# Attention scores in one PSUM region instead of two, with a third transposed-score bank and a second output bank

## The edit

Phase 1 uses the region PA alone, for every half of every query tile. PB's first bank becomes a third bank for the transposed scores of phase 2, and its second bank takes the sums and the broadcast reciprocals, which were in PF. PE2 and PF become two output banks, one for even groups and one for odd groups. The product with V runs two key chunks behind the exponentials instead of one, with six `ptb` buffers in place of four. Several waits that are repeated in every tile or key chunk are now given once.

```diff
-    ptb = [al(f"ptb{i}", [128, 512], BF16, offset=S0 + i * 1024) for i in range(4)]
+    ptb = [al(f"ptb{i}", [128, 512], BF16, offset=S0 + i * 1024) for i in range(6)]
...
-    regs = [dict(ap=PA, free_v=VT_V, free_a=VT_A), dict(ap=PB, free_v=VT_V, free_a=VT_A)]
-    reg_i = [0]
-    stbank = [dict(ap=PC, exp=0), dict(ap=PD, exp=0)]
-    NPB = 4
-    pbuf_user = [0] * NPB
+    reg = dict(ap=PA, free_v=VT_V, free_a=VT_A)
+    stbank = [dict(ap=PC[:, :], exp=0), dict(ap=PD[:, :], exp=0),
+              dict(ap=PB[:, 0:512], exp=0)]
+    sums_ap = PB[:, 512:1024]
+    NPB = 6
+    pbuf_user = [0] * 6
     nmxT_used = [0, 0]
     bcast_used = [0, 0]
-    pv_free0 = [0]
+    pvbank = [dict(ap=PE2, free=0), dict(ap=PF, free=0)]
     bc_last = [0]
-    bc_ev0 = [0, 0]
...
-                vparts = []
-                lastr = None
-                for (off, wd) in halves:
-                    r = regs[reg_i[0] % 2]
-                    reg_i[0] += 1
-                    lastr = r
+                cix = 8
+                vm = 0
+                for hi, (off, wd) in enumerate(halves):
                     nmm = (wd + 511) // 512
                     for m in range(nmm):
                         k0 = off + m * 512
                         n = min(512, off + wd - k0)
                         wts = ()
                         if m == 0:
-                            wts = (("sQL%d" % qp, qhist[tb]), ("sKV", KVTOT),
-                                   ("sT", VT_T), ("sC", CTOT),
-                                   ("sV", r["free_v"]), ("sA", r["free_a"]))
+                            wts = (("sV", reg["free_v"]), ("sA", reg["free_a"]))
+                            if hi == 0 and qtl == 0 and hg == 0:
+                                wts = wts + (("sQL%d" % qp, qhist[tb]), ("sKV", KVTOT),
+                                             ("sT", VT_T), ("sC", CTOT))
                         do("tensor", lambda e, hg=hg, qtl=qtl, H=H, k0=k0, n=n,
-                           a=r["ap"], off=off, qp=qp: e.matmul(
-                               a[:, k0 - off: k0 - off + n],
+                           off=off, qp=qp: e.matmul(
+                               PA[:, k0 - off: k0 - off + n],
                                q_sb[qp][:, hg * 512 + qtl * 128: hg * 512 + (qtl + 1) * 128],
                                k_sb[:, H * S + k0: H * S + k0 + n],
                                start=True, stop=True),
                            inc="sT" if m == nmm - 1 else None, waits=wts)
                     pe_sc = cnt("sT")
-                    cix = 8 + (qtl % 2) * 2
-                    dst = 12 + gp * 4 + qtl if False else 0
-                    vm = do("vector", lambda e, a=r["ap"], wd=wd, cix=cix, nh=len(vparts):
-                            e.reduce_max(stats[:, cix + nh:cix + nh + 1], a[:, 0:wd],
-                                         axis=AX.X, negate=True),
+                    if hi == 0:
+                        vm = do("vector", lambda e, wd=wd, cix=cix: e.reduce_max(
+                            stats[:, cix:cix + 1], PA[:, 0:wd], axis=AX.X, negate=True),
                             inc="sV", waits=(("sT", pe_sc),))
-                    vparts.append((cix + len(vparts), vm))
-                    r["free_v"] = vm
-                if len(vparts) == 2:
-                    vm = do("vector", lambda e, c0=vparts[0][0], c1=vparts[1][0]:
-                            e.tensor_tensor(stats[:, c0:c0 + 1], stats[:, c0:c0 + 1],
-                                            stats[:, c1:c1 + 1], op=ALU.min),
-                            inc="sV", waits=(("sV", vparts[1][1]),))
-                c0 = vparts[0][0]
-                vc = do("vector", lambda e, c0=c0, gp=gp, qtl=qtl: e.tensor_copy(
-                    nmx_bf[:, gp * 4 + qtl:gp * 4 + qtl + 1], stats[:, c0:c0 + 1]),
+                    else:
+                        vm2 = do("vector", lambda e, wd=wd, cix=cix: e.reduce_max(
+                            stats[:, cix + 1:cix + 2], PA[:, 0:wd], axis=AX.X,
+                            negate=True), inc="sV", waits=(("sT", pe_sc),))
+                        vm = do("vector", lambda e, cix=cix: e.tensor_tensor(
+                            stats[:, cix:cix + 1], stats[:, cix:cix + 1],
+                            stats[:, cix + 1:cix + 2], op=ALU.min),
+                            inc="sV", waits=(("sV", vm2),))
+                    reg["free_v"] = vm
+                vc = do("vector", lambda e, cix=cix, gp=gp, qtl=qtl: e.tensor_copy(
+                    nmx_bf[:, gp * 4 + qtl:gp * 4 + qtl + 1], stats[:, cix:cix + 1]),
                     inc="sV", waits=(("sV", vm),))
-                do("tensor", lambda e, a=lastr["ap"], gp=gp, qtl=qtl: e.matmul(
-                    a[0:1, 896:1024],
+                do("tensor", lambda e, gp=gp, qtl=qtl: e.matmul(
+                    PA[0:1, 896:1024],
                     nmx_bf[:, gp * 4 + qtl:gp * 4 + qtl + 1], ident[:, :],
                     start=True, stop=True),
                    inc="sT", waits=(("sV", vc), ("sT", nmxT_used[gp])))
                 pe_tr = cnt("sT")
-                ev = do("scalar", lambda e, a=lastr["ap"], gp=gp, qtl=qtl: CP(
-                    e, nmxT_sb[gp][0:1, qtl * 128:(qtl + 1) * 128], a[0:1, 896:1024]),
+                ev = do("scalar", lambda e, gp=gp, qtl=qtl: CP(
+                    e, nmxT_sb[gp][0:1, qtl * 128:(qtl + 1) * 128], PA[0:1, 896:1024]),
                     inc="sA", waits=(("sT", pe_tr),))
-                lastr["free_a"] = ev
+                reg["free_a"] = ev
                 nmx_evs.append(ev)
             nmx_ready = nmx_evs[-1]
 
-            def mk_ph2(tb=tb, hg=hg, H=H, gp=gp, sp=sp, qp=qp, nmx_ready=nmx_ready):
+            def mk_ph2(tb=tb, hg=hg, H=H, gp=gp, sp=sp, qp=qp, nmx_ready=nmx_ready,
+                       gidx=tb * NQH + hg):
                 nkc = tb * 4 + 4
+                pvb = pvbank[gidx % 2]
                 pend_pv = []
 
                 def emit_pv(kc, pb, j0, cw):
-                    wpv = (("sA", stbank[kc % 2]["exp"]),)
+                    wpv = (("sA", stbank[kc % 3]["exp"]),)
                     if kc == 0:
-                        wpv = wpv + (("sV", pv_free0[0]), ("sA", bc_last[0]),
-                                     ("sV", CONSTV))
-                    do("tensor", lambda e, kc=kc, H=H, pb=pb, j0=j0, cw=cw, nkc=nkc:
-                       e.matmul(PE2[:, j0 * 128: j0 * 128 + cw],
-                                vtm[:, kc * 1024 + H * 128: kc * 1024 + (H + 1) * 128],
-                                ptb[pb][:, j0 * 128: j0 * 128 + cw],
-                                start=(kc == 0), stop=(kc == nkc - 1)),
+                        wpv = wpv + (("sV", pvb["free"]), ("sA", bc_last[0]))
+                    do("tensor", lambda e, kc=kc, H=H, pb=pb, j0=j0, cw=cw, nkc=nkc,
+                       a=pvb["ap"]: e.matmul(
+                           a[:, j0 * 128: j0 * 128 + cw],
+                           vtm[:, kc * 1024 + H * 128: kc * 1024 + (H + 1) * 128],
+                           ptb[pb][:, j0 * 128: j0 * 128 + cw],
+                           start=(kc == 0), stop=(kc == nkc - 1)),
                        inc=None, waits=wpv)
                     do("tensor", lambda e, kc=kc, pb=pb, j0=j0, cw=cw, nkc=nkc:
-                       e.matmul(PF[0:1, j0 * 128: j0 * 128 + cw], ones_bf1[:, 0:1],
+                       e.matmul(sums_ap[0:1, j0 * 128: j0 * 128 + cw], ones_bf1[:, 0:1],
                                 ptb[pb][:, j0 * 128: j0 * 128 + cw],
                                 start=(kc == 0), stop=(kc == nkc - 1)),
                        inc="sT")
...
-                    bk = stbank[kc % 2]
+                    bk = stbank[kc % 3]
                     pb = kc % NPB
-                    wts = (("sA", nmx_ready), ("sV", CONSTV))
+                    wts = ()
+                    if kc == 0:
+                        wts = (("sA", nmx_ready), ("sV", CONSTV))
                     if bk["exp"]:
                         wts = wts + (("sA", bk["exp"]),)
                     do("tensor", lambda e, kc=kc, j0=j0, cw=cw, H=H, hg=hg, qp=qp,
...
                                                 bias=0.0, scale=1.0),
                                    inc="sA", waits=wex)
                     pend_pv.append((kc, pb, j0, cw))
-                    if len(pend_pv) > 1:
+                    if len(pend_pv) > 2:
                         emit_pv(*pend_pv.pop(0))
                 while pend_pv:
                     emit_pv(*pend_pv.pop(0))
                 pe_grp = cnt("sT")
                 vrc = do("vector", lambda e, gp=gp: e.reciprocal(
-                    recT_sb[gp][0:1, :], PF[0:1, 0:512]), inc="sV",
+                    recT_sb[gp][0:1, :], sums_ap[0:1, 0:512]), inc="sV",
                     waits=(("sT", pe_grp),))
                 do("tensor", lambda e, gp=gp: e.matmul(
-                    PF[:, 0:512], ones_f[:, :], recT_sb[gp][0:1, :],
```

(22 more changed lines are left out.)

## What the kernel has to compute

```python
def attn(x, w_in, w_out):             # x: (8, 2048, 4096), 32 q heads, 8 kv heads, D = 128
    ...                               
    scores = jnp.einsum('bqhgd,bkhd->bhgqk', qg, k) * scale
    scores = jnp.where(causal[None, None, None, :, :], scores, -1e+30)
    probs = jax.nn.softmax(scores, axis=-1)
    out = jnp.einsum('bhgqk,bkhd->bqhgd', probs, v)
    out = out.reshape(B, S, E)
    return jnp.einsum('bse,fe->bsf', out, w_out)

x = x + _layernorm(attn(_layernorm(x), w_in, w_out))
x = x + _layernorm(ffn(_layernorm(x)))    # a product with sign(weight), scaled by a router
```

## The kernel as it stood

| what | us |
|---|---|
| time, median of 2 runs | 11275.33 (11268.77 to 11281.9) |
| the profiled execution, its own time | 11124.43 |
| its span on the slowest core | 11122.9 |
| TensorE matmuls busy | 6867.3 (62%) |
| VectorE busy | 2530.9 (23%) |
| ScalarE busy | 1619.8 (15%) |
| reciprocal of the sums (line 586), 128 times | 428.2 busy |

### Profiler output for the unedited kernel

How to read it: one execution, slowest core, us unless ns; L and a number is a source line. 1 busy time by engine, 2 the same in 40 slices (tenths; PEclk the granted TensorE clock), 3 DMA queues, 4 the chain that set the end, 5 groups by cost and what they waited for, 6 DMA issues and landing times.

```text
span 11122.9 us, 80317 instructions; the slowest of 8 cores (11098.0 to 11122.9 us)
## 1 busy us (share of the span) xinstructions
PE 6867.3 (62%) x23688; PEld 2316.7 (21%) x24128; DVE 2530.9 (23%) x2884; ACT 1619.8 (15%) x2905; POOL 248.5 (2%) x283
## 2 busy tenths in 40 slices
PE   1477777855466666666677777758886115888700
PEld 1233333321111111111111111113333001333300
DVE  3211111022322222222222222210001445000144
ACT  2100000011111111111111111110000222111111
POOL 0011111000000000000000000000000000000000
PEclk6688888965555555555555555559998556999855
DMA  2221122220000000000000000022111222111133
GB/s 86 65 40 36 39 40 40 51 72 7 22 4 4 4 19 3 3 3 3 3 3 3 3 3 3 3 81 47 47 47 58 110 113 68 45 45 45 45 141 140
DMA packets 118385, 443.86 MB, mean 40 GB/s; under 512 B 13665, under 2 KB 87521, under 8 KB 88033
## 3 DMA queue, kind: packets, MB, share of 16 engines
q0 software_dynamic: 16912, 119.74, 5.9%
q10 hardware_dynamic: 12962, 176.18, 4.1%
q1 hardware_dynamic: 88128, 142.78, 3.5%
HBM read 415.78 MB, written 142.61 MB: 50 GB/s over the span
## 4 chain that ended last, share of the span: by engine, by line
PE 60%; DVE 16%; DMA 11%; issue 7%; ACT 5%; another core or an unknown queue 1%; POOL 1%; DVEq 0%; ACTq 0%; POOLq 0%; SPq 0%
PE PE L535 5%; PE PF L541 5%; DVE stats L498 5%; PE PB L355 4%; PE PA L355 4%; DVE recT_sb L586 4%; DMA wq_sb<-wqkv 3%; PE PC L567 3%; PE PC L557 3%; PE PB L814 3%; PE PA L814 3%; PE PB L652 3%; PE PA L488 3%; PE PA L652 3%; PE PD L567 3%
## 5 line engine op out<-in xcount | busy, mean ns | idle before, releaser
L586 DVE RECIPROCAL recT_sb<-PF 1x512 f32<-1x512 f32 x128 | 428.2, 3346 | 2563.8 <-PE PF L541 2563.8
L535 PE MATMUL PE<-ptb,vtm 128*128 128x512 bf16 (+3 forms) x1255 | 675.1, 538 | 21.6 <-issue 9.6
L541 PE MATMUL PF<-ptb,ones_bf 128*1 128x512 bf16 (+3 forms) x1280 | 664.7, 519 | 11.7 <-issue 11.7
L512 PE MATMUL PB<-ident,nmx_bf 128*1 128x128 bf16 x384 | 101.7, 265 | 820.4 <-DVE nmx_bf L509 820.4
L355 PE MATMUL PB<-arena,wq_sb 128*128 128x512 bf16 x2006 | 472.9, 396 | 121.2 <-DMA wq_sb<-wqkv 118.5
L589 PE MATMUL PF<-recT_sb,ones_f 1*128 1x512 f32 x256 | 261.2, 1121 | 460.5 <-DVE recT_sb L586 460.5
L355 PE MATMUL PA<-arena,wq_sb 128*128 128x512 bf16 x2006 | 472.4, 395 | 106.4 <-DMA wq_sb<-wqkv 104.1
L498 DVE TENSOR_REDUCE stats<-PA 128x1 f32<-128x1024 f32 (+4 forms) x384 | 400.8, 1044 | 526.2 <-PE PA L488 521.8
L576 ACT ACTIVATE ptb<-PC 128x512 bf16<-128x512 f32 (+1 forms) x640 | 355.4, 555 | 924.7 <-PE PC L567 924.7
L576 ACT ACTIVATE ptb<-PD 128x512 bf16<-128x512 f32 (+2 forms) x640 | 328.2, 513 | 760.2 <-PE PD L567 760.2
L488 PE MATMUL PA<-k_sb,q_sb 128*128 128x512 bf16 (+2 forms) x645 | 313.2, 569 | 142.7 <-ACT nmxT_sb L28 108.3
(11 more groups left out here) (181 smaller groups left out, 6645.9 us busy)
## 6 DMA issues: line engine op xcount, KB each, us to landing
x_t<-xin ACTq DMA_DIRECT2D x32, 2048.0 KB, 9.2
wq_sb<-wqkv POOLq DMA_DIRECT2D x48, 1024.0 KB, 8.6
wslot<-wout POOLq DMA_DIRECT2D x32, 1024.0 KB, 17.2
x2s<-ln2tmp SPq DMA_DIRECT2D x16, 2048.0 KB, 6.3
wslot<-wffn POOLq DMA_DIRECT2D x32, 1024.0 KB, 16.7
x_t<-x2s ACTq DMA_DIRECT2D x16, 2048.0 KB
out<-y_t SPq DMA_DIRECT2D x16, 2048.0 KB, 9.8
Qs<-qout_sb SPq DMA_DIRECT2D x128, 128.0 KB, 6.8
```

The lines of the kernel that those rows point to most:

```text
L535: e.matmul(PE2[:, j0 * 128: j0 * 128 + cw], vtm[:, kc * 1024 + H * 128: kc * 1024 + (H + 1) * 128], ptb[pb][:, j0 * 128: j0 * 128 + cw], s ...
L541: e.matmul(PF[0:1, j0 * 128: j0 * 128 + cw], ones_bf1[:, 0:1], ptb[pb][:, j0 * 128: j0 * 128 + cw], start=(kc == 0), stop=(kc == nkc - 1)),
L586: vrc = do("vector", lambda e, gp=gp: e.reciprocal(recT_sb[gp][0:1, :], PF[0:1, 0:512]), inc="sV", waits=(("sT", pe_grp),))
```

## Expected

Attention was taken as bound by TensorE in program order at granted clock 0.50, with phase 2 streaming and phase 1 a chain of latencies. The terms 287 + 50 - 20 = 317 us gave 11590 us, range 11510 to 11645 us.

## Timing with the edit

New time over old: 1.026, so slower.

The changed kernel is slower: 11435.87 us (median of 11 runs, 11420.6 to 11665.13) against 11191.22 us (median of 10 runs, 11124.61 to 11302.88). The ratio is 1.026, with a 95% interval of 1.0231 to 1.0289; that is 0.026 x 11191.22 = 291 us (259 to 323). The forecast was slower, 11590 us.

What follows compares the result with a forecast made beforehand.

Steps and rivals of the forecast that it cites:

- The first term: Phase 1, tiles over 1024 keys: second-half matmuls wait for the first reduction, 1.12 us for 256 tiles, 287 us lost.
- The second term: Phase 1: the next tile's scores wait for ScalarE's copy out of PA, 0.1 to 0.2 us for 384 tiles, some 50 us.
- The third term: Phase 2: third score bank, deeper lag and second output bank give back some 20 us at most; V product waited 21.6 us.
- the sum is 317 us, so 11590 us: Whole kernel: the losses of 287 and 50 us less the 20 us gain, giving a time of 11590 us.
- The strongest way to end not slower: Phase 1: shorter wait lists remove most 0.39 us gaps, handovers cost half; 160 us lost, 11435 us; within 2% had chance 0.11.
- small gain inside the same gaps: Phase 1, gaps ahead of the scores: waits dropped from the instructions gain little, with no separate size given.

Runs made afterwards that it cites:

- one region for all: The kernel before with all phase-1 scores in PA, PB unused and phase 2 untouched: 11434.27 us, ratio 1.0229, attention 314.5 us longer than before.

## Afterwards

### Why the prediction was right in its mechanism and wrong in its time

**The main cause.** The slowdown comes from the second half of the scores of each long tile. With one PSUM region its matmuls must wait until VectorE has reduced the first half; with two they ran while that reduction was going on. The second reduction then starts 1.15 us after the end of the first (for 768 columns) instead of 0.08 us before it. Three measurements show that this is it. The two blocks of queries with at most 1024 keys did not change, while the other two, whose tiles have a second half, grew by 3.50 and 5.10 us in each of 32 groups. The changed kernel with only the second half put back in the second region took 11159.47 us, a ratio to the kernel before of 0.9996 (0.9952 to 1.004). And the old kernel with both halves of a tile in one region, and nothing else changed, had an attention stage 280.7 us longer, where the full change made it 285.6 us longer.

**The terms.** The prediction summed three. The measured ones are differences of the length of attention, from its first to its last reciprocal, one traced execution of each kernel.

| term | predicted us | measured us | from |
|---|---|---|---|
| second half waits for the reduction | +287 | +280.7 | one region per tile, in the old kernel |
| scores wait for ScalarE's copy | +50 | +33.8 | one region for all, 314.5, less 280.7 |
| third score bank, lag, output banks, shorter lists of waits | -20 | -28.9 | full change, 285.6, less 314.5 |
| sum | +317 | +285.6 | |

The last two measured terms are differences, so the sum comes out by itself. A kernel that isn't in them bears them out: the changed kernel with the second half back in its own region should keep 33.8 - 28.9 = 4.9 us, and it was 5.5 us longer than the kernel before.

- The first term was too high by 2%. It was built from a handover of 0.25 us, the matmuls (0.83 us for 768 columns), 0.11 us to the reduction and the lost overlap of 0.08 us, and the trace after shows the same pieces in a tile with 768 columns: 0.25, 0.80, 0.10 and 0.08 us.
- The second term, the next tile's scores waiting for the copy out of the same region, was sized at 0.1 to 0.2 us a tile and used at about 0.13 (50 us over 384 tiles). The gap grew from 0.39 to 0.49 us, so 0.10 x 384 = 38 us by the rows, and 33.8 us by the difference of the two runs.
- The third term was capped at the 21.6 us that the product with V had waited before. It came out as 28.9 us. That cap was read from one group of phase 2 only; four more of the page before have 38.7 us of idle time between them (11.7, 12.4, 9.4 and 5.2). The gain lies at the start of a group, where the first product with V came right behind the second key chunk. In the old kernel it started 0.74 us after the start of the matmul ahead of it (0.73 to 0.78 in nearly every group), where 0.53 to 0.54 us is the spacing in the stream; in the changed kernel it starts 0.53 to 0.54 us behind (0.32 to 0.33 in the first block, where the matmul ahead is shorter). That is 0.20 us x 128 groups = 26 us. The rest of phase 2 was a stream of matmuls almost without gaps before and is so now, so there was next to nothing to win there. Whether the deeper lag, the added banks or the shorter lists of waits closed the 0.20 us was not run by itself and stays open.

The start of phase 2 in the kernel before, TensorE alone:

```profile
5035.11 0.60 PE L567 MATMUL PD<-nmxT_sb,ones_bf 1*128 1x512 bf16 x1
5035.85 0.59 PE L535 MATMUL PE<-ptb,vtm 128*128 128x512 bf16 x1
5036.36 0.58 PE L541 MATMUL PF<-ptb,ones_bf 128*1 128x512 bf16 x1
```

and in the kernel after (on another core than the rows above, with the same spacing in every group outside the first block):

```profile
3331.41 0.60 PE L568 MATMUL PB<-nmxT_sb,ones_bf 1*128 1x512 bf16 x1
3331.95 0.61 PE L533 MATMUL PE<-ptb,vtm 128*128 128x512 bf16 x1
3332.49 0.58 PE L540 MATMUL PB<-ptb,ones_bf 128*1 128x512 bf16 x1
```

**What failed: the base.** The prediction added its 317 us to 11275.33 us, the median of two runs, and gave 11590 us with a range from 11510. With ten runs the kernel before has a median of 11191.22 us, 84 us lower. The same sum on that base is 11508 us, and the measured 11435.87 us lies 72 us below it, within the margin of 80 us that the range had on its lower side. On the base of 11275.33 us the same sum put it outside. The step "the sum is 317 us, so 11590 us" took two runs as the level of the kernel. It did so although the profiled execution, in the same table, took 11124.43 us: a spread of 1.3% between executions of one kernel was to be seen, and it was half of the effect. The rest of the miss is the sum itself: 317 us, where the two medians lie 245 us apart, the two lowest times 296 us, and attention, in the profiled executions, 286. Half of the sum's excess over attention is the term for ScalarE's copy, 50 us against 33.8.

**The other side.** The strongest way to end not slower was said to be that the shorter lists of waits take away most of the 0.39 us gaps and the handovers cost half of what was counted: 160 us lost, 11435 us. That time is the measured one to 1 us, by luck: neither condition held in the changed kernel, which lost 245 us by the medians and 286 us in attention, and 11435 came of 160 us on a base that was 84 us too high. Of the mechanism half is true. In the old kernel with its two regions, giving the four standing waits once made attention 162.3 us shorter. But with one region the scores behind a copy wait for that copy in earnest, and the met waits are worked through meanwhile: with the long lists the gap was 0.49 us, and with the short ones it was 0.49 us too. So the shorter lists brought the change nothing in phase 1; the prediction's "small gain inside the same gaps" holds for the changed kernel and would have been wrong by 160 us for the old one.

The Trainium skill (Perfetto Trace Analysis, section Matmuls) says that independent groups of matmuls should rotate through different PSUM banks, so that ScalarE or VectorE empties one while the next is being written. This case agrees: giving up the rotation between the halves of a tile cost 280.7 us in attention, and giving it up between tiles cost 33.8 us more.

### What to carry to other kernels

Give spare PSUM banks to the place where TensorE waits for another engine to empty one, read from the idle time before the matmuls, and not to a stretch in which its matmuls already follow each other without gaps. When a change gives a buffer to another use, price the overlap that it had: here one reduction and one short set of matmuls that had run side by side, 256 times 1.1 us. Before you add a sum to a median of two runs, hold it against every other time of the same kernel that you have, and make the range at least as wide as they differ. Where the whole time scatters, measure the changed stage by itself, between two instructions that every version has.

### What the runs showed of the hardware that was not expected

Waits that are long met cost TensorE time when it has just run dry. In the old kernel each set of scores carried six waits. With four of them given once per block, the instructions in the profile fell from 80317 to 77701 while 440 more matmul records were caught (23688 and 24128), so 3056 fewer. That is 4 waits x 764, the number of times that phase 1 starts a set of scores (768) less the 4 that keep their waits: each wait was an instruction of its own. The Trainium skill (Perfetto Trace Analysis, section Identifying Dependency Chains) says that further wait conditions may be put in as separate instructions ahead of the one that waits; the count agrees, and the price is this case's: 162.3 us / 384 tiles = 0.42 us for four waits, about 0.11 us each, at a granted clock of 0.50. Behind a real wait that ends later they cost nothing that the rows show: with scores that waited for ScalarE's copy out of their own region the gap was 0.49 us with six waits and with two.

The profile of the old kernel put the 0.39 us gap ahead of the scores down to ScalarE's copy, because the copy ended just then. The kernel with four waits fewer started its scores before that copy began. A releaser that the code doesn't wait for is a coincidence; the list of waits in the code is to be read beside it.
